# Products that nobody reads in the empty TensorE slots of a tridiagonalization

## The edit

In the block that builds `A`, TensorE gets four products of the identity with 512 columns of the tables, between the transposition and the product with `tmp`. In the steps, a slot in which `early.products` issued nothing gets one product of the identity, of 256 columns in part 0 and of 384 in part 1. All of them write bank 3 of PSUM, which nothing reads in this stage, and they wait for nothing. `products` now tells whether the slot was filled.

```diff
             T.transpose(bank[0][:, 0:N], adj[:], ident).then_inc(pe0, 1)
+            for _ in range(4):
+                T.matmul(bank[3][:, 0:GW], ident, tab[:, 0:GW], start=True, stop=True)
             pe.wait_ge(dve0, 16)
...
+    AFTER = 384
...
+            def busy(columns):
+
+                T.matmul(bank[3][:, 0:columns], ident, tab[:, 0:columns], start=True, stop=True)
...
             for t in range(STEPS):
-                early.products(pe, t, 0)
+                if not early.products(pe, t, 0):
+                    busy(256)
                 if t < STEPS - 1:
                     pe.wait_ge(s["qx_ready"], t + 1)
                     T.matmul(YB[:, 0:1], minusA[:], col(QX), start=True, stop=True).then_inc(s["y_ready"], 1)
                     least_row(t + 1)
-                early.products(pe, t, 1)
+                if not early.products(pe, t, 1):
+                    busy(AFTER)
...
             mm.then_inc(p4_ready, 1)
-        if g == GROUPS:
-            return
+            return True
+        if g is None or g == GROUPS or (j, part) in ((1, 0), (2, 0), (3, 1)):
+            return False
...
             mm.then_inc(p3_ready, 1)
+        return True
```

## The computation

```python
x = x + L0_gnn(layernorm(x), adj)   # two layers relu(adj @ (h @ W + b)), then an LSTM over windows of 1 to 4 nodes
x = x + L0_ffn(layernorm(x))        # 8 experts, the best 2 of each row
x = x + L1_gnn(layernorm(x), adj)   # spectral: needs U, see below
x = x + L1_ffn(layernorm(x))        # LSTM over the 128 nodes

def L1_gnn(features, A):
    deg = sum(A, 0) + sum(A, 1) - diagonal(A)
    L_norm = rsqrt(deg)[:, None] * (diag(deg) - A) * rsqrt(deg)[None, :]
    _, U = eigh(L_norm)
    agg = einsum('mn,bnd->bmd', U.T, features)
    return einsum('nm,bmd->bnd', U, relu(agg @ W1 + b1) @ W2 + b2)
```

## The kernel as it stood

| | before |
|---|---|
| time, median of 3 runs | 2154.72 us (2153.98 to 2154.9) |
| the profiled execution's own time | 2154.37 us |
| its span in the profile | 2152.6 us |
| mean granted clock | 0.928 |
| TensorE (PE) busy | 1727.7 us, 80% |
| TensorE weight loads (PEld) busy | 1088.3 us, 51% |
| VectorE (DVE) busy | 1328.7 us, 62% |
| ScalarE (ACT) busy | 925.5 us, 43% |

### One profiled run, no edit

How to read it: one execution, slowest core, us unless ns; L and a number is a source line. 1 busy time by engine, 2 the same in 40 slices (tenths; PEclk the granted TensorE clock), 3 DMA queues, 4 the chain that set the end, 5 groups by cost and what they waited for, 6 DMA issues and landing times. The chain is left out here.

```text
span 2152.6 us, 27229 instructions
## 1 busy us (share of the span) xinstructions
PE 1727.7 (80%) x6687; PEld 1088.3 (51%) x6687; DVE 1328.7 (62%) x5219; ACT 925.5 (43%) x2475; POOL 273.1 (13%) x480
## 2 busy tenths in 40 slices
PE   2555999996465778989936999999998556999998
PEld 1444667775122234422235677777766434555554
DVE  3656444445888888887575889883064677344443
ACT  2663444444362333423311466666666113233332
POOL 0111111101000000000001233333333001001000
PEclk9999999999987889999965999999999786899999
DMA  5000000000000000000010000000000000000000
GB/s 161 1 1 0 1 1 1 1 1 1 0 0 0 0 1 0 0 0 1 0 39 0 1 0 0 0 0 0 0 1 1 0 0 0 5 16 10 19 10 19
DMA packets 14544, 15.89 MB, mean 7 GB/s; under 512 B 1780, under 2 KB 11768, under 8 KB 13816
## 3 DMA queue, kind: packets, MB, share of 16 engines
q1 hardware_dynamic: 14456, 14.95, 2.6%
HBM read 10.75 MB, written 4.19 MB: 7 GB/s over the span
## 5 line engine op out<-in xcount | busy, mean ns | idle before, releaser
L1275 PE MATMUL psum<-wide,Wih 128*128 128x512 f32 (+1 forms) x504 | 323.2, 758 | 119.9 <-DVE win_o L1329 61.5
L1542 PEld LDWEIGHTS psum<-Whh,hT 128*128 128x128 f32 x2048 | 248.4, 192 | 61.7 <-issue 55.4
L1542 PE MATMUL psum<-Whh,hT 128*128 128x128 f32 x2048 | 249.3, 275 | 0.0
L1525 PE MATMUL psum<-wide,Wih 128*128 (+1 forms) x516 | 242.7, 593 | 1.1 <-PEq L1449 1.1
L1275 PEld LDWEIGHTS psum<-wide,Wih 128*128 128x128 f32 x504 | 103.2, 209 | 249.2 <-issue 100.3
L1573 ACT ACTIVATE scaled<-psum,weight 128x128 f32<-128x128 f32 x512 | 145.9, 369 | 125.5 <-PE psum L1542 125.5
L1594 POOL TENSOR_TENSOR total<-total,scaled 128x512 f32<-128x512 f32 x112 | 143.0, 1277 | 244.8 <-ACT scaled L1573 244.8
L1559 ACT ACTIVATE hT<-psum,b 128x512 f32<-128x512 f32 x258 | 167.6, 695 | 6.9 <-PE psum L1525 5.7
L244 PEld LDWEIGHTS psum<-Q_,h 128*128 128x128 f32 x250 | 65.4, 314 | 148.1 <-ACT h L260 76.9
L1278 PE MATMUL psum<-win_o,Whh 128*128 128x512 f32 (+1 forms) x288 | 137.4, 559 | 0.0
L244 PE MATMUL psum<-Q_,h 128*128 128x126 f32 (+62 forms) x250 | 81.3, 423 | 69.6 <-DVE Q_ L312 68.7
(11 more groups left out here) (535 smaller groups left out, 3034.6 us busy)
## 6 DMA issues: line engine op xcount, KB each, us to landing
out<-x SPq DMA_DIRECT2D x16, 256.0 KB, 3.4
tab<-in_tables SPq DMA_DIRECT2D x1, 1378.5 KB, 6.0
Wih<-in_Wih SPq DMA_DIRECT2D x1, 1024.0 KB, 5.1
Whh<-in_Whh SPq DMA_DIRECT2D x1, 1024.0 KB, 7.8
Wih<-in_W SPq DMA_DIRECT2D x1, 1024.0 KB, 6.2
Whh<-in_W SPq DMA_DIRECT2D x1, 1024.0 KB, 8.3
L_gnn_Wg<-in_L_gnn_Wg SPq DMA_DIRECT2D x2, 64.0 KB, 5.8
L_gnn_W<-in_L_gnn_W SPq DMA_DIRECT2D x2, 64.0 KB, 3.8
```

The costliest lines, as they stand in the source:

```text
L1275: mm = T.matmul(bank[4 * j + gate][:, 0:cols], wih[:, w], at(p, batches, count, i * 2 + j, s), start=True, stop=s == 0)
L1525: T.matmul(bank[2 * (n % 2) + c][:, :], prm["W1"][:, e * HIDDEN + c * N:e * HIDDEN + (c + 1) * N], xnT[:, bass.ds(g, 1), :].rearrange("p a ...
L1542: mm = T.matmul(bank[4 + e % 2][:, at], hT[e % 2][c][:, at], prm["W2"][:, w:w + DIM], start=c == 0, stop=c == 1)
```

## Measured

Run time went down by 1.3%.

| | before | after |
|---|---|---|
| time, median | 2154.35 us (2153.93 to 2154.9, 4 runs) | 2126.07 us (2123.56 to 2128.45, 4 runs) |
| ratio | | 0.9868, 95% interval 0.9851 to 0.9886 |
| the profiled execution's own time / span | 2154.37 / 2152.6 us | 2128.45 / 2126.7 us |
| mean granted clock | 0.928 | 0.825 |
| TensorE busy | 1727.7 us, 80% | 1820.6 us, 86% |

A forecast was written before the change was run, and what follows sets the result against it. The prediction took the tridiagonalization's 126 dependent steps, the first 540 us, to bound the kernel. Terms of -15, -71 and +2 us gave -84 us, near 2071 us; it predicted 2073 us, range 2056 to 2130.

The forecast's parts named there:

- What bounds the stage, and that it ran at the lower level before: Tridiagonalization: 126 dependent steps bound the kernel for the first 540 us, with TensorE at 1.2 GHz although the record says 1.00.
- The clock rises at the start and stays up through the stage: Tridiagonalization: four dense start products, some 8 us, then fillers in empty slots raise TensorE's clock until the stage ends.
- Steps without layers gain 0.2 to 0.3 us each, 15 us together: In 62 steps without layers, VectorE's 0.87 us wait for L244's product loses 0.2 to 0.3 us, -15 us.
- Layer steps go from 4.47 to 3.35 us, 71 us together: In 64 steps with layers, products halve and fit beside the chain; a step falls to about 3.35 us, -71 us.
- With the clock up throughout, 2071 us: Whole kernel, clock raised through the tridiagonalization: -15 and -71 us, start +2 us, together -84 us, near 2071 us.
- The other side: Clock stays low; 384-column fillers delay L244, some 0.7 us more in 77 steps, about 2210 us; slower by over 0.2%: 0.14.
- The middle case: TensorE's clock flips between its two levels in the tridiagonalization, landing around 2115 us; no separate chance given.

## Looking back

### Why the prediction was right in its way and wrong in its size

The kernel went from 2154.35 to 2126.07 us, ratio 0.9868 (0.9851 to 0.9886). 2073 us was forecast, with a range of 2056 to 2130: the way was right, the gain a third of the forecast. The main cause of what was measured: the fillers raise TensorE's clock for only a part of the time, and almost only in the steps that also hold the layers' products (granted clock 0.63 to 0.71 there, which gave 44 us); in the steps without layers it stays at 0.50 but for some 7 us, the fillers of 384 columns delay the next row product, and 18 us are lost.

- *What bounds the stage, and that it ran at the lower level before.* Right. The record's 1.00 for the first 540 us was doubted because a 128x512 instruction took 1061 ns at least there. With only the four start products added the record reads 0.50 after 19 us, and steps 3 to 48 take 172.7 us as they did before the change.
- *The clock rises at the start and stays up through the stage.* This step failed, and it is the one that missed the size. The start products did raise the clock, but it fell again at 19.1 us, in step 0, under the fillers and 6 us before TensorE goes idle for the load of `x` (12.78 us, from 25.0 us on); why it fell there is open. Alone the start products changed nothing (2154.72 us). Behind that, TensorE was busy for 99.81 of 100 us and stayed at 0.50. With 512 columns in every filler it rose in step 4 and stayed up until step 48, with TensorE busy for 91 of 100 us, and steps 3 to 48 took 161.3 us instead of 188.2: the fillers of 256 and 384 columns were too thin.
- *Steps without layers gain 0.2 to 0.3 us each, 15 us together.* As a price at the higher level it was right: 3.38 us against 3.66 in the two steps that ran so, and 11 us over steps 3 to 48 with 512 columns. At the lower level, where they ran, each lost about 0.35 us. Fillers in these steps alone gave 2177.03 us, 22 us slower.
- *Layer steps go from 4.47 to 3.35 us, 71 us together.* The price was right, its extent was not: some groups of four took 16.8 us, others 13.7 us, where 13.4 was forecast for all. Fillers in these steps alone gave 2110.38 us, so dropping all other fillers is better than the change as it is. What pulled the clock down there is shown, but for one point: in the group of four steps read from the trace of the whole change, both falls come about two microseconds behind a bias product of one row and 512 columns; and with the two bias products of each group replaced by products of 128 rows, of the same columns and nearly the same length, the clock stayed at 0.99 to 1.00, the stretch from step 49 to step 115 fell from 250.7 to 216.9 us and the time to 2097.89 us, while TensorE was busy for less of the time. A rival, that the higher clock idles the engine and so undoes itself, would have kept the flips. The open point is that this run changed the numbers in the array along with the rows; rows and values weren't told apart.
- *With the clock up throughout, 2071 us.* With 512 columns in every filler and the one-row bias products replaced it was 2063.37 us, 92 us gained where the sum had 84: 80 us from step 49 to step 115 where the sum had 71, and 14 us in the steps without layers where it had 15. So the terms came out close, in a kernel with other products in the slots, and the miss is in the condition above them.
- *The other side: thin fillers at a low clock cost 0.7 us in 77 steps, 2210 us.* It came true in the steps without layers, at half the price. The 1.7 us for a filler of 384 columns was right (1.65 us); what was overlooked is that the row product behind it does not wait for all of it: its first weights load under the filler, it starts 0.21 us before the filler's end in the record, and it takes 0.56 us where it took 0.69. VectorE's wait grew by 0.35 us. The middle case, a clock that flips, was put at 2115 us, between the two sums and with no terms or chance of its own; that it lies near what came is luck. The prediction had the evidence: before the change TensorE was 95% busy in the layer steps and never left the lower level.

The Trainium skill, page "TensorE: Matmul & The Clock Gate", section "What's actually happening", says that the throttled state is the default, that there are two states, and that busyness releases it. Two levels and a rise under dense products are what these runs show; but an engine busy for 99.81 of 100 us stayed at the lower one, so a profile's busy share is not the busyness meant there. The section "HAM oscillation — how this bites in real kernels" of that page puts the falls of its kernel down to waits for DMA between bursts of products. One fall here agrees with it: with 512 columns in every filler and the one-row products replaced, the clock was up again when TensorE went idle at 24.4 us for the load of `x`, and was down from 29.0 us on. The flips in the layer steps do not agree, since replacing the one-row products ended them while the engine became less busy, not more.

### What to carry to other kernels

Before counting on a higher TensorE clock, read the granted clock and the duration of one known product in that very stretch: a busy share near 100% says nothing of it, and a filler that does not raise the clock only costs (here 0.35 us a step), so put fillers only where a trace shows that they raise it. Look for products of one row (as a bias that is added by a product) in the stretch before adding more work around them: here, replacing two of them, by products that add something else than the biases, gave another 28 us, as much as the whole change had. Work that raises the clock ahead of a long wait is lost: in the one kernel here whose clock was up when TensorE went idle for 13 us, it was down before the wait had ended, and in the others it had fallen before.

### What the hardware showed that was not expected

- One-row products of 512 columns kept TensorE busy and let its clock fall: granted clock 0.63 and 0.71 with them in two windows of 80 us, 0.99 and 1.00 without, at fewer busy microseconds (69 against 78). Row count and values were changed together.
- More columns in a filler made the steps shorter: with 512 and 512 columns the step whose row has 108 columns took 3.45 us, with 256 and 384 it took 4.11 us.
- The record of the clock reads 1.00 until its first entry, whatever the clock is: the same steps took 172.7 us in all, with 1.00 recorded in one kernel and 0.50 in another.
- The time can spread where the clock flips: two runs of one kernel gave 2112.84 and 2084.51 us, and four of another 2108.91 to 2118.81 us, against 2061.98 to 2064.79 us in four runs with the clock up from step 4 on. The whole change, whose clock flips too, stayed within 5 us.
